# Self-attention of a Perceiver block: the last tile's products split round the first tile's turns and scores

## What was changed

In TensorE's order the last tile's products are split: values, keys and the first half of the queries, then the turns of tile 0, then the second half of the queries, then the scores of tile 0; for tile 1 the keys are turned ahead of the queries. VectorE takes tile 0's queries ahead of the second part of the roots and of the last tile's copy, and sums the last tile's squares after the mask of tile 1. ScalarE takes the keys ahead of loading the tanh table, does both tanh of tile 0 ahead of its exponentials, copies the last tile's values behind these, and squares the last tile from SBUF after the scores of tile 1. The projection's weights are laid out with those of keys and values first.

```diff
--- before.py
+++ after.py
@@ -896,7 +896,7 @@
 
     d, ps, psf, hT = c.d, c.ps, c.psf, c.hT
     parts = Carve(m.sap)
-    aWqh, aWql, aWkvh, aWkvl, hTh, hTl = [parts(128, 2, 1024) for _ in range(6)]
+    aWkvh, aWkvl, aWqh, aWql, hTh, hTl = [parts(128, 2, 1024) for _ in range(6)]
     aWq, aWkv, aWout = m.aWq, m.aWkv, m.aWout
     ar = Carve(m.sa)
     sq = [ar(128, 24, 64) for _ in range(2)]
@@ -1046,13 +1046,18 @@
             turn_last_pe(e, w, k)
             emptied[k] = c.hT_dve((sa, k))
         project(2, (2, 3, 0, 1))
-        for t in range(3, NT):
+        for t in range(3, NT - 1):
             project(t)
+        project_pe(e, w, NT - 1, (2, 3, 0), emptied)
         turn_q(0)
         turn_k(0)
+        project(NT - 1, (1,))
         scores(0)
         for t in range(1, NT + 2):
-            if t < NT:
+            if t == 1:
+                turn_k(t)
+                turn_q(t)
+            elif t < NT:
                 turn_q(t)
                 turn_k(t)
             if t == NT:
@@ -1153,21 +1158,21 @@
                 e.tensor_tensor(Eh, Eh, caus.unsqueeze(1).broadcast_to([128, 8, 64]), ALU.mult).then_inc(masked.at((t, u)), 1)
 
         ended(w)
-        for t in range(NT):
+        for t in range(NT - 1):
             project(t)
             if t == 0:
                 norm_tile_rms(e, w, SA_EARLY)
                 norm_tile_rms(e, w, NT - 1)
-            if t == NT - 1:
-                norms(1)
-                w.wait_ge(*gamma("in"))
-                take_q(0)
             if t == 1:
                 for k in range(2):
                     take_low(e, w, k)
             squares(t)
             if t == 3:
                 norms(0)
+        w.wait_ge(*gamma("in"))
+        take_q(0)
+        norms(1)
+        project(NT - 1)
         mask(0)
         for t in range(1, NT + 2):
             then.dve(e, w, t)
@@ -1179,6 +1184,8 @@
                 finish(t - 2)
             if t < NT:
                 mask(t)
+            if t == 1:
+                squares(NT - 1)
             if t == NT:
                 then.dve_last(e, w)
 
@@ -1225,6 +1232,16 @@
             e.activation(sq[t % 2], src, ACT.Square).then_inc(sq_out.at(t), 1)
             e.copy(vx[:, t, :, 0:64], ps[:, bank(t, 3), :].rearrange("p (a c) -> p a c", c=64)).then_inc(v_out.at(t), 1)
 
+        def values(t):
+            w.wait_ge(*qkv(t))
+            w.wait_ge(*qk_out(t))
+            e.copy(vx[:, t, :, 0:64], ps[:, bank(t, 3), :].rearrange("p (a c) -> p a c", c=64)).then_inc(v_out.at(t), 1)
+
+        def squares(t):
+            w.wait_ge(*sq_sum(t - 2))
+            w.wait_ge(*qk_out(t))
+            e.activation(sq[t % 2], qk[:, t, :, :], ACT.Square).then_inc(sq_out.at(t), 1)
+
         def norms(part):
             u = tiles(part)
             w.wait_ge(*sq_sum(u.stop - 1))
@@ -1240,11 +1257,14 @@
             w.wait_ge(*c.scored((sa, t)))
             if t >= 2:
                 w.wait_ge(*c.summed((sa, t - 2)))
+            Eh = [flat(E[t % 2][:, 8 * u:8 * u + 8, :]) for u in range(2)]
+            for u in (0, 1) if t == 0 else (0,):
+                e.activation(Eh[u], ps[:, u, :], ACT.Tanh, scale=1.0 / 50.0).then_inc(c.exp_a.at((sa, t, u)), 1)
             for u in range(2):
-                Eh = flat(E[t % 2][:, 8 * u:8 * u + 8, :])
-                e.activation(Eh, ps[:, u, :], ACT.Tanh, scale=1.0 / 50.0).then_inc(c.exp_a.at((sa, t, u)), 1)
+                if t and u:
+                    e.activation(Eh[u], ps[:, u, :], ACT.Tanh, scale=1.0 / 50.0).then_inc(c.exp_a.at((sa, t, u)), 1)
                 w.wait_ge(*c.exp_a((sa, t, u)))
-                e.activation(Eh, Eh, ACT.Exp, scale=6.25).then_inc(c.exp_b.at((sa, t, u)), 1)
+                e.activation(Eh[u], Eh[u], ACT.Exp, scale=6.25).then_inc(c.exp_b.at((sa, t, u)), 1)
 
         def finish(t):
             w.wait_ge(*c.o_turned((sa, t)))
@@ -1262,10 +1282,10 @@
         for t in range(4, NT - 1):
             project(t)
         norms(1)
+        take_k(0)
         e.activation(c.sd[:, 0:1], c.ident[:, 0:1], ACT.Tanh).then_inc(c.ac.at(), 1)
-        take_k(0)
-        project(NT - 1)
         scores(0)
+        values(NT - 1)
         for t in range(1, NT + 2):
             then.act(e, w, t)
             if t >= 2:
```

## The computation

```python
x = _rmsnorm(tokens, norm_w)                     # of _layernorm(x)
q = (x @ Wq).reshape(b, n, QH, DH).transpose(0, 2, 1, 3)      # 16 heads of 64
kv = x @ Wkv                                                  # 8 heads each
...
q = _mh_rmsnorm(q, q_gamma)                      # q / |q| * (gamma + 1) * 8
k = _mh_rmsnorm(k, k_gamma)
sim = jnp.einsum('bhgid,bhjd->bhgij', q, k)
sim = jnp.tanh(sim / SOFTCLAMP) * SOFTCLAMP      # SOFTCLAMP = 50
sim = sim * DH ** (-0.5)
sim = jnp.where(causal, neg, sim)
attn = jax.nn.softmax(sim, axis=-1)
out = jnp.einsum('bhgij,bhjd->bhid', attn, v)
...
return out @ Wout
```

## Baseline

| what | value |
|---|---|
| median of 3 runs | 1891.1 us (1890.92 to 1898.77) |
| profiled execution, its own time | 1894.32 us |
| its span in the profile | 1892.5 us |
| PE busy / weight loads / DVE / ACT / POOL | 96% / 81% / 68% / 50% / 48% |
| one of the last tile's matmuls on the chain | 0.23 us |
| DVE: copy of tile 7's queries and keys (L1109) | 1.76 us from 716.39 |
| DVE: roots' clamp and reciprocal (L1118, L1120) | 0.19 and 0.60 us from 718.06 |
| DVE: take of tile 0's queries (L1126) | 1.16 us from 718.81 |
| DVE: sum of a tile's squares (L1113) | 1.75 us |
| ACT: one tanh, one exponential (L1245, L1247) | 0.60 and 0.63 us |
| ACT: copy of a tile's values (L1226) | 0.58 us |
| PE: last product ends | 716.2 us |
| PE: twelve turns of tile 0 (L164) | 1.47 us from 716.19 |

### One profiled run, no edit

The page is one execution under the profiler, slowest core; times in us unless marked ns, Lnnn a source line. Parts: engine busy times, 40 slices in busy tenths (PEclk is TensorE's granted clock), DMA queues, the critical chain, the costliest instruction groups (busy, mean ns, idle before and its releaser), DMA issues.

```text
span 1892.5 us, 44195 instructions
## 1 busy us (share of the span) xinstructions
PE 1814.2 (96%) x17738; PEld 1537.7 (81%) x17738; DVE 1279.9 (68%) x2720; ACT 943.0 (50%) x2050; POOL 912.4 (48%) x1183
## 2 busy tenths in 40 slices
PE   6999999999999999999999999999999999899998
PEld 5788888888878777898999999999999977656665
DVE  6887888888888875666766767666667646752222
ACT  3676666666667744454444444444444424512221
POOL 5877777777787525445433333333333213512322
PEclk9999999999999997999999999999999999999999
DMA  5112111121110110044222222223322025041110
GB/s 160 37 50 58 37 37 37 39 69 37 37 37 3 58 49 1 4 130 122 62 61 62 62 62 62 62 71 80 89 67 62 1 78 217 21 169 31 24 32 13
DMA packets 50746, 113.08 MB, mean 60 GB/s; under 512 B 4928, under 2 KB 37264, under 8 KB 49008
## 3 DMA queue, kind: packets, MB, share of 16 engines
q1 hardware_dynamic: 46128, 105.13, 18.8%
q0 software_dynamic: 4416, 5.12, 1.6%
HBM read 105.78 MB, written 5.37 MB: 59 GB/s over the span
## 4 chain that ended last, share of the span: by engine, by line
PE 78%; DVE 10%; ACT 6%; issue 3%; DMA 2%; POOL 1%; SPq 0%; POOLq 0%; DVEq 0%; ACTq 0%
PE ps L164 8%; PE ps L104 7%; PE ps L2628 6%; PE ps L500 5%; PE ps L481 5%; PE ps L1693 5%; PE ps L458 4%; PE ps L2652 3%; PE ps L475 2%; PE ps L1694 2%; PE ps L410 2%; DVE arena L1805 2%; DMA wsb<-in_ctxT 2%; DVE arenaR L1799 2%; PE ps L1680 2%
## 5 line engine op out<-in xcount | busy, mean ns | idle before, releaser
L574 DVE TENSOR_REDUCE arena<-ps 128x1 f32<-128x400 f32 (+1 forms) x512 | 257.6, 565 | 83.2 <-PE ps L458 82.8
L729 ACT ACTIVATE arena<-ps 128x384 f32<-128x384 f32 (+1 forms) x512 | 223.3, 524 | 94.2 <-PE ps L481 93.8
L1693 PE MATMUL ps<-arenaR 128*128 128x386 f32 x768 | 242.9, 374 | 1.1 <-DVE arenaR L1799 1.1
L813 POOL TENSOR_TENSOR arena<-arena 128x512 f32<-128x512 f32 (+1 forms) x152 | 196.8, 1295 | 81.5 <-ACT arena L729 74.2
L1909 ACT CAST arenaR<-ps 128x512 fp32r<-128x512 f32 (+1 forms) x256 | 116.8, 509 | 199.6 <-PE ps L164 198.7
L1694 PE MATMUL ps<-arenaR 128*128 128x194 f32 x768 | 194.3, 253 | 0.0
L1799 DVE TENSOR_TENSOR arenaR<-ps,arenaR 128x512 fp32r<-128x512 f32 (+1 forms) x256 | 138.9, 585 | 28.5 <-ACT arenaR L1909 28.5
L1694 PEld LDWEIGHTS ps<-arenaR 128*128 128x128 f32 x768 | 147.5, 192 | 0.0
L1693 PEld LDWEIGHTS ps<-arenaR 128*128 128x128 f32 x768 | 145.4, 189 | 1.4 <-DVE arenaR L1799 1.4
L1934 ACT ACTIVATE wsb<-ps,arena 128x1200 f32<-128x1200 f32 x64 | 81.0, 1265 | 131.5 <-DVE arena L1858 131.5
L1805 DVE TENSOR_REDUCE arena<-ps 128x1 f32<-128x400 f32 (+1 forms) x256 | 137.2, 567 | 0.6 <-PE ps L1683 0.6
(11 more groups left out here) (371 smaller groups left out, 4888.1 us busy)
## 6 DMA issues: line engine op xcount, KB each, us to landing
wsb<-in_ctx SPq DMA_DIRECT2D x16, 1152.0 KB
wsb<-in_ctxT SPq DMA_DIRECT2D x16, 800.5 KB, 5.0
wsb<-in_ctxT SPq DMA_DIRECT2D x32, 400.2 KB, 7.5
gu<-in_m_gu SPq DMA_DIRECT2D x8, 1536.0 KB, 18.8
arena<-in_ctxT SPq DMA_DIRECT2D x15, 800.5 KB, 5.1
arena<-in_ctxT SPq DMA_DIRECT2D x30, 400.2 KB, 7.2
dn<-in_m_dn SPq DMA_DIRECT2D x8, 768.0 KB, 11.3
wsb<-in_f_w SPq DMA_DIRECT2D x2, 1024.0 KB, 6.2
```

Of the source, the lines that this page charges most:

```text
L574: e.tensor_reduce(mx4[n % 2][:, u, i:i + 1], ps[:, at("look", n, i, u), 0:400 + (i == 3)], AX.X, ALU.max).then_inc(c.maxed.at((n, i, u)), 1)
L729: e.activation(v[:, u, 0:128 * GN[s]], ps[:, at("st", n, s, u), 0:128 * GN[s]], ACT.Exp).then_inc(c.exp_a.at((x0, n, s, u)), 1)
L813: e.tensor_tensor(sums_p[0:k], sums_p[0:k], v[0:k, :, 128 * t:128 * t + 128], ALU.add).then_inc(added_p.at((n, s)), 1)
L1693: e.matmul(o, PTh[:, t, :], v[:, t, 0:386], start=(t == 0), stop=False)
```

## Expected

TensorE, at half speed, was taken to bound the kernel where the change acts. An earlier start (4.0 us) plus full clock (10.2 us), less 1.7 us for uncovered waits, gave 12.5 us: 1878.6 us, range 1876.0 to 1888.0.

## Timing with the edit

The edit hardly moved the run time (-0.43%).

The kernel after took 1884.07 us in the median of 7 runs (1880.28 to 1887.81); the kernel before, in 7 runs beside it, 1894.36 us (1887.19 to 1899.05). The ratio on record is 0.9957, with a 95% interval of 0.9938 to 0.9975: faster, by about 8 us (5 to 12 us). The two medians lie 10.3 us apart, within that interval. The profiled execution took 1880.45 us, with a span of 1878.6 us and a mean granted clock of 0.996, against 1892.5 us and 0.990 before.

What follows compares the result with a forecast made beforehand.

Steps and rivals of the forecast that it cites:

- an earlier start of the first tile's value products: On TensorE, tile 0's value products start near 721.9 us instead of 725.88: 4.0 us won.
- the clock behind it: Behind 725.88 us, half clock lasted to about 746.2 us; 20.3 us at half are worth 10.2 us.
- uncovered waits: 1.7 us taken off for waits a faster TensorE uncovers: first output's normalisation, VectorE's late squares ahead of tile 2's queries.
- a stretch with 4.30 us busy of 6: Such a TensorE stretch kept clock 1.00, so the gap after the last products, idle some 1.5 us, should keep it.
- nearly all of the 12.5 us should reach the end: Work behind the changed stretch is dense on TensorE, so nearly all of the 12.5 us should shorten the kernel.
- the late copy of the last tile's values: Tile 0's value products wait for this copy, which follows the second exponential, and start near 721.9 us.
- The way to a slower kernel: Last tile's eviction and squares delay tiles 1 and 2, clock low, GpSimd's roots late: some 6 us lost, 1897 us; slower 0.04.

## Afterwards

### Why the prediction was right in direction and range, and where its sum failed

- **Main cause.** The kernel is faster mainly because TensorE keeps its full clock behind the last products of self-attention. Before, it had two waits there, 2.36 us for the first tile's queries and 2.03 us for a tanh, and the granted clock then was 0.50 from about 722 to 746 us; the 32 value products of a tile took 3.68 us instead of 2.00 us. After, the clock is 1.00 from 716 to 750 us in both profiles. Filling those two waits of the old kernel with needless products, nothing else on TensorE changed (and GpSimd's next task held back so that it met no mask), made it 0.9965 of its time; the change itself makes 0.9957.
- **The sum over the stretch held in the profiles.** The forecast took 4.0 us for an earlier start of the first tile's value products and 10.2 us for the clock behind it, less 1.7 us for uncovered waits: 12.5 us from the end of the products to tile 3's turns. Profiles show 32.4 us before and 20.0 us after, 12.4 us won: 4.3 us ahead of the value products and 8.1 us behind, where 10.2 less 1.7 is 8.5. With the waits filled and the old order the stretch took 22.7 us, so 9.7 us are the clock's and 2.7 us the order's. The forecast's 4.0 us is thus not the order's alone: the second tile's turns took 2.79 us at the low clock and 1.50 us at the full one, and these 1.3 us are the clock's. The opposite test agrees: with an added wait of 3.3 us ahead of the scores of the new kernel, the clock fell again, and the stretch took 32.5 us, some 9 us more than the wait explains.
- **The price of the low clock was a little high.** The forecast priced 20.3 us at half clock at 10.2 us, as if all work went twice as fast at full clock. Both the value products (3.68 and 2.00 us) and the folds (3.67 and 2.00 us) took 1.84 times as long at the low clock, which makes about 9.3 us (an estimate from these two). The allowance of 1.7 us covered this too; of the waits that it names, the one for the first output's normalisation came (0.60 us), and no products waited for the late squares.
- **The clock stayed in the profiles, as forecast.** The forecast judged from a stretch with 4.30 us busy of 6 that the clock would stay; after, the stretches of 3 us from 716 to 725 us had 2.58, 2.17 and 2.22 us busy, and it stayed.
- **What failed is the step from one profile to all executions.** The forecast held that nearly all of the 12.5 us should reach the end. Between the two profiled executions it did: 1894.32 and 1880.45 us, 13.9 us. But the median is 1884.07 us, 5.5 us above the forecast 1878.6 us, and the gain about 8 us. That the profile's span is 1878.6 us too is chance: the forecast is a time and not a span, and it took rows of an execution of 1894.32 us off a median of 1891.1 us. Over 52 timed executions of the old kernel the mean clock was 0.9907 and the mean span 1889.8 us, over 7 of the new one 0.9943 and 1882.0 us, which is 7.8 us less. So both profiles lean towards a large gain: the old kernel's span of 1892.5 us is 2.7 us above its mean, and the new one's 1878.6 us is 3.4 us below its own. The mean clocks stand for some 35 and 21 us at half clock, 14 us less, where this stretch alone takes 24 to 27 us in the profiles of the old kernel. By a straight line through the 52 executions (1470 us of span for a whole unit of mean clock) the clock's part of the 7.8 us is 5.3 us; if every microsecond at half clock costs half a microsecond it is 6.8 us. Either is below the 9.7 us of the stretch, and 1.0 to 2.5 us are left for the order. The mis-sized term is the one for the clock.
- **Why it is smaller in the mean is open.** In the old kernel the clock does not stay low here for 24 us every time: one execution had a span of 1880.9 us with a mean clock of 0.996, about 15 us at half clock in all. In the new kernel five of seven executions had 0.993 or 0.994, more low clock than in its profiles at 0.996 and 0.997, and no profile of these five was kept; whether it then falls behind the last products or elsewhere was not seen. The 52 were also timed on two chips (medians 1891.86 and 1889.53 us) and not beside the 7; against the 7 of the old kernel that were, the means differ by 10.0 us, and their clocks are not on record. So the shares in the mean are estimates.
- **A smaller step failed too.** The value products were to wait for the late copy of the last tile's values. The copy was done at 720.74 us; they waited for the masks, which took 2.42 us for two beside GpSimd's scaling, against 0.69 us for one that ran alone. They began at 720.89 us, some 0.3 us sooner than forecast once the 0.7 us that this execution was ahead are counted.
- **The way to a slower kernel did not come.** VectorE's late eviction and squares fitted in, and no products waited more than 0.6 us for it. The split itself pays little in a profile: with all four of the last tile's products ahead of the first turns again, the stretch takes 21.4 us instead of 20.0 us, at clock 1.00. But in the mean that kernel gained less (0.9985, from 0.9964 to 1.0006), and its mean clocks went down to 0.988. That the filled gap makes a fall rarer would fit this, but it is not shown; the interval overlaps that of the change.

### What to carry to other kernels

Where TensorE bounds a kernel, price a wait of a few us by what the clock does behind it: here, in profiles, keeping TensorE busy in 4.4 us of waits was worth 9.7 us, and the new order another 2.7 us. Before reordering, test with needless products in the waits; they part the clock from the order, as long as the faster TensorE moves nothing else into a collision. And when the low clock varies from execution to execution, take the gain from many executions with their mean clocks, not from one pair of profiles.

### What the runs showed of the hardware

- The low clock outlasted the idle time by far. In the kernel before, TensorE was busy for 6.00 of 6 us from 728 to 734 and from 734 to 740 us and the clock stayed at 0.50; it came back near 746 us. Elsewhere in the same execution a fall began and ended within 6 us (0.80 of full from 1683 to 1686 and 0.63 from 1686 to 1689 us). What decides the length stays open; the work behind the long one is turns, scores, value products and folds, as it is in the kernel after at full clock.
- VectorE's masks and GpSimd's products held each other up. A mask of 128x512 takes 0.69 us alone; two took 4.79 us beside a GpSimd product of 4.58 us, and 7.11 us beside a scaling of 1.90 us and a product that itself took 5.08 us. A GpSimd scaling of 1.04 us took 1.50 us beside the masks of the new kernel's first tile. The Trainium skill, page "SBUF — State Buffer", section "Who interferes with whom", says that a VectorE instruction with two inputs in SBUF contends with a GpSimd instruction that reads SBUF, and that what they share is an exclusive lock. The traces agree: both inputs of a mask are in SBUF; the product of 4.58 us began at 735.78 us, the first of the two masks at 736.72 us, and both were done only at 741.51 us, behind the product's end at 740.36 us. In the new kernel a take of queries, which reads PSUM, took 1.21 us beside a GpSimd scaling and beside a product, and 1.23 us with GpSimd idle.
- So a faster TensorE can move a harmless GpSimd task under VectorE's masks: filling the waits alone gave 0.9986, with that task held back 0.9965.
